# Mixture of graph experts on one core: scatters that add in the DMA, half tiles and one-hots moved in the count stage, front reordered

## The diff under test

Four things are changed.
- The steps of the second layer scatter with `compute_op=add` into `out`. `gather_prev`, `add_prev` and the buffer `prev` are gone. ScalarE's relu now releases the scatter; a scatter waits for the one before it.
- Of the half tiles of the count stage, three more come just ahead of group 4 and three more just ahead of group 16; the others are spread over the groups, so their number is the same. `w0_max` and what follows it move by a group or two.
- One-hots are built three groups ahead instead of two (four buffers as before).
- In the front, the gate products of tiles 0 to 7 come before the last tile's transposes, those of tiles 8 and 9 after the first six half tiles; the last tile's high part comes before the fp16 copy of the first weights; `edge_columns` comes before `wr_low(0)`, and its second part, now `edge_checks`, after it.

```diff
--- before
+++ after
...
@@ -57,6 +58,9 @@
     ACT_TILES = range(NT - 4, NT - 1)
 
     AHEAD = 6
+    MORE, MORE_AT = 3, (4, 16)
+
+    LEAD = 3
     L0 = FC * len(NC)
     KT = E * NT
     NS = (TOP_K * N + E * (P - 1)) // P
@@ -118,7 +122,6 @@
         ones_row = at("ones_row", 185920, [1, P], F32)
         bound = at("bound", 186432, [1, 8], F32)
         Rout = at("Rout", 190016, [P, 3, D], F32)
-        prev = at("prev", 190016, [P, 2, D], F32)
         upper32 = at("upper32", 190016, [P, P], F32)
         b1r = at("b1r", 196160, [P, 2, D], F32)
         dst_c = at("dst_c", 200256, [EP, CH, G], F32)
@@ -256,7 +259,7 @@
                  "mean_ready dev_ready absB_ready ct_ps ct_evac ct_stored wl_hi wl_lo w1max w1max_T w1row w1all w1scale "
                  "w1_hi w1_lo wins_ready rank_ps slots_ready eidx_ready tab_scat tab_in pre_ready nodes_ready "
                  "l0_full l0_sum l0_hi l0_lo b0_scaled h_stored c_ps csel0_ready csel1_ready h_ps "
-                 "hsel_ready r_biased a_full a_hi a_lo at_ps agT_hi agT_lo z_full z_read relu_ready res_ready "
+                 "hsel_ready r_biased a_full a_hi a_lo at_ps agT_hi agT_lo z_full z_read res_ready "
                  "cr_ps cr_ready rest_ps rest_evac pre_ready2 upper_ready").split()
         S = {n: sem(n) for n in names}
         r_stored = [sem(f"r_stored{k}") for k in range(3)]
@@ -268,7 +271,6 @@
         b1_in = [sem(f"b1_in{k}") for k in range(2)]
         ctg_in = [sem(f"ctg_in{k}") for k in range(2)]
         hg_in = [sem(f"hg_in{k}") for k in range(2)]
-        prev_in = [sem(f"prev_in{k}") for k in range(2)]
         res_out = [sem(f"res_out{k}") for k in range(2)]
         ctr_in = sem("ctr_in")
         x_in = [sem(f"x_in{j}") for j in range(NT // 2)]
@@ -315,7 +317,9 @@
         UNITS = 2 * KT
 
         def units_by(g):
-            return AHEAD + (g + 1) * (UNITS - AHEAD) // G
+
+            more = sum(MORE for k in MORE_AT if g >= k)
+            return AHEAD + more + (g + 1) * (UNITS - AHEAD - MORE * len(MORE_AT)) // G
 
         def tiles_by(g):
             return units_by(g) // 2
@@ -513,19 +517,12 @@
                     in_offset=bass.IndirectOffsetOnAxis(ap=tab[:, i, 0:1], axis=0),
                     bounds_check=N - 1, oob_is_err=False).then_inc(ctr_in, 16)
 
-            def gather_prev(i):
-                nc.gpsimd.indirect_dma_start(
-                    out=prev[:, i % 2, :], out_offset=None, in_=out,
-                    in_offset=bass.IndirectOffsetOnAxis(ap=tab[:, i, 2:3], axis=0),
-                    bounds_check=N - 1, oob_is_err=False).then_inc(prev_in[i % 2], 16)
-
             with pool.If(need_slow != 0):
                 pool.wait_ge(S["l0_full"], KT)
                 gather_rest(0)
             pool.wait_ge(S["c_ps"], 1)
             gather_ct(2)
             pool.wait_ge(S["out_init"], 16)
-            gather_prev(0)
             pool.wait_ge(S["h_stored"], 16 * KT)
             gather_h(0)
             gather_h(1)
@@ -542,14 +539,16 @@
                     if i + 1 < NS:
                         pool.wait_ge(S["cr_ps"], i + 1)
                         gather_rest(i + 1)
+
                 pool.wait_ge(S["res_ready"], i + 1)
+                if i >= 1:
+                    pool.wait_ge(res_out[(i - 1) % 2], 16 * ((i - 1) // 2 + 1))
                 nc.gpsimd.indirect_dma_start(
                     out=out, out_offset=bass.IndirectOffsetOnAxis(ap=tab[:, i, 2:3], axis=0),
                     in_=tb[:, i % 2, :], in_offset=None,
-                    bounds_check=N - 1, oob_is_err=False).then_inc(res_out[i % 2], 16)
-                pool.wait_ge(res_out[i % 2], 16 * (i // 2 + 1))
-                if i + 1 < NS:
-                    gather_prev(i + 1)
+                    bounds_check=N - 1, oob_is_err=False, compute_op=ALU.add).then_inc(res_out[i % 2], 16)
+            for q in range(2):
+                pool.wait_ge(res_out[q], 16 * ((NS - 1 - q) // 2 + 1))
 
 
         @block.scalar
@@ -625,11 +624,13 @@
 
             high_parts(0)
             for t in range(NT):
-                if t + 1 < NT:
+                if t + 1 < NT - 1:
                     high_parts(t + 1)
                 if t == 2:
                     second_rows()
                 halves_T(t)
+                if t == NT - 3:
+                    high_parts(NT - 1)
                 if t == 6:
                     gate_high()
                 if t == 7:
@@ -654,13 +655,13 @@
             act.wait_ge(S["upper_ready"], 1)
             need_slow = act.value_load(flag_i[:], min_val=0, max_val=1)
             with act.If(need_slow == 0):
-                source_rows(0)
-                source_rows(1)
+                for g in range(LEAD):
+                    source_rows(g)
                 for g in range(G):
-                    if g + 2 < G:
-                        source_rows(g + 2)
-                    if g in (4, 15, 31):
-                        wr_high(1 + (4, 15, 31).index(g))
+                    if g + LEAD < G:
+                        source_rows(g + LEAD)
+                    if g in (4, 16, 31):
+                        wr_high(1 + (4, 16, 31).index(g))
             with act.Else():
                 for e in range(1, E):
                     wr_high(e)
@@ -726,7 +727,7 @@
             def relu(i):
                 act.wait_ge(S["z_read"], i + 1)
                 nc.scalar.activation(tb[:, i % 2, :], tb[:, i % 2, :], ACT.Relu, scale=gate_of[:, i:i + 1]
-                                     ).then_inc(S["relu_ready"], 1)
+                                     ).then_inc(S["res_ready"], 1)
 
             for i in range(NS):
                 with act.If(need_slow != 0):
@@ -852,6 +853,7 @@
                 link(ins)
                 V.tensor_tensor(col_c[:], col_c[:], row[0:EP, 0:1, :].to_broadcast([EP, CH, G]), ALU.subtract)
 
+            def edge_checks():
                 mn, mx = row[0:1, 0, :], row[0:1, 1, :]
                 for q, w in enumerate(SPANS):
                     gs = slice(q * QG, (q + 1) * QG)
@@ -1021,8 +1023,9 @@
                 if t == 7:
                     w0_scales(0)
                     gate_low()
+            edge_columns()
             wr_low(0)
-            edge_columns()
+            edge_checks()
             scale_b0(0)
 
             dve.wait_ge(S["C_zero"], 16)
@@ -1052,19 +1055,19 @@
 
             links_before = chain[0]
             with dve.If(need_slow == 0):
-                hots(0)
-                hots(1)
+                for g in range(LEAD):
+                    hots(g)
                 r_out(0)
                 for g in range(G):
-                    if g in (1, 12, 26):
-                        w0_max(1 + (1, 12, 26).index(g))
-                    if g in (3, 14, 28):
-                        w0_scales(1 + (3, 14, 28).index(g))
-                    if g in (6, 17, 33):
-                        wr_low(1 + (6, 17, 33).index(g))
-                        scale_b0(1 + (6, 17, 33).index(g))
-                    if g + 2 < G:
-                        hots(g + 2)
+                    if g in (1, 13, 26):
+                        w0_max(1 + (1, 13, 26).index(g))
+                    if g in (3, 15, 28):
+                        w0_scales(1 + (3, 15, 28).index(g))
+                    if g in (6, 18, 33):
+                        wr_low(1 + (6, 18, 33).index(g))
+                        scale_b0(1 + (6, 18, 33).index(g))
+                    if g + LEAD < G:
+                        hots(g + LEAD)
                     add_counts(g)
                     for r in range(tiles_by(g - 1) if g else 1, tiles_by(g)):
                         r_out(r)
@@ -1277,20 +1280,12 @@
                 V.scalar_tensor_tensor(out=tb[:, i % 2, :], in0=ps_a[i % 2][:], scalar=sc[:, ALPHA, bass.ds(e_i, 1)],
                                        in1=b1r[:, i % 2, :], op0=ALU.mult, op1=ALU.add).then_inc(S["z_read"], 1)
 
-            def add_prev(i):
-                dve.wait_ge(S["relu_ready"], i + 1)
-                dve.wait_ge(prev_in[i % 2], 16 * (i // 2 + 1))
-                V.tensor_tensor(tb[:, i % 2, :], tb[:, i % 2, :], prev[:, i % 2, :], ALU.add
-                                ).then_inc(S["res_ready"], 1)
-
             for i in range(NS):
                 if i >= 1:
                     z_out(i - 1)
                 dve.wait_ge(S["a_hi"], i + 1)
                 V.scalar_tensor_tensor(out=ahl[:, 1, :], in0=ring[0][:], scalar=inv_of[:, i:i + 1], in1=ahl[:, 0, :],
                                        op0=ALU.mult, op1=ALU.subtract).then_inc(S["a_lo"], 1)
-                if i >= 1:
-                    add_prev(i - 1)
                 dve.wait_ge(S["at_ps"], i + 1)
                 V.tensor_copy(agT[:, 1, :, :].rearrange("p c n -> p (c n)"), ps_t[1][:, 0:D]
                               ).then_inc(S["agT_lo"], 1)
@@ -1303,7 +1298,6 @@
                 if i in (2, 3):
                     w1_low(E - 1, i - 2)
             z_out(NS - 1)
-            add_prev(NS - 1)
 
 
         @block.tensor
@@ -1344,9 +1338,10 @@
```

(12 more changed lines are left out.)

## What the kernel has to compute

```python
h = maximum(layernorm(x), 0)                       # 1250 nodes x 512; 40000 edges (src, dst), sorted by dst
gates = softmax(h @ gate_W + gate_b)               # 4 experts
top_v, top_i = top_k(gates, 2)
inv_deg = where(deg > 0, 1 / maximum(deg, 1), 0)   # deg: edges that end in a node
for e in range(4):
    z = h
    for l in range(2):
        aggr = segment_sum(z[src], dst) * inv_deg
        z = relu(aggr @ Wl[e, l] + bl[e, l] + z @ Wr[e, l])
    expert_outs.append(z)
out = sum over the two chosen experts of (their z at the node) * top_v
return x + out
```

## Baseline

| | before |
|---|---|
| median of 3 runs | 657.67 us (655.71 to 657.7) |
| profiled execution: its own time | 657.25 us |
| profiled execution: span of the trace | 655.5 us |
| TensorE busy | 590.5 us, 90% of the span |
| VectorE busy | 410.5 us, 63% |
| ScalarE busy | 292.6 us, 45% |
| GpSimd busy | 137.5 us, 21% |
| granted TensorE clock, mean | 0.978 of full |
| the front (inputs, layernorm, transposes) | up to about 47 us |
| the count stage | 47 to 214 us |
| the 23 steps of the second layer | about 384 us to the end |

### Its profile

One profiled execution on the slowest core, in us unless ns is written; L12 is line 12 of the kernel. 1 busy time (PEld: TensorE's weight loads), 2 busy tenths in 40 slices (PEclk: granted clock), 3 DMA queues, 4 the chain that ended last, 5 costly groups with the idle time before them and its releaser, 6 DMA issues.

```text
span 655.5 us, 10906 instructions
## 1 busy us (share of the span) xinstructions
PE 590.5 (90%) x3489; PEld 309.0 (47%) x3489; DVE 410.5 (63%) x985; ACT 292.6 (45%) x573; POOL 137.5 (21%) x152
## 2 busy tenths in 40 slices
PE   2377979799999899999999999999999999999990
PEld 2243535445544456644444444554555554555440
DVE  7877999999987768659897663452424242424230
ACT  5657989999983045433523322322222222222220
POOL 2010000000000103830200212434343434343311
PEclk9999999899999889999999999999999999999996
DMA  8846525142111992467673742434433434433410
GB/s 261 266 137 229 191 77 197 49 153 101 61 65 67 299 306 78 151 195 229 225 249 117 260 140 75 120 134 124 133 107 119 121 134 119 135 107 118 121 45 6
DMA packets 44612, 95.43 MB, mean 146 GB/s; under 512 B 11678, under 2 KB 11678, under 8 KB 44480
## 3 DMA queue, kind: packets, MB, share of 16 engines
q1 hardware_dynamic: 31104, 49.64, 23.0%
q0 software_dynamic: 13440, 44.87, 21.4%
HBM read 63.43 MB, written 32.45 MB: 146 GB/s over the span
## 4 chain that ended last, share of the span: by engine, by line
PE 72%; DVE 12%; DMA 5%; issue 5%; ACT 4%; DVEq 1%; POOL 0%; SPq 0%; POOLq 0%; ACTq 0%
PE ring L1614 14%; PE ps_a L1576 9%; PE ps_a L1568 9%; PE ps_z L1369 7%; PE ring L1538 6%; PE ring L1353 6%; PE ring L1471 5%; PE ps_a L1369 4%; PE ps_a L1538 3%; DVE hotA L1033 2%; PE ring L1511 2%; DMA W32b<-in_L_gnn_Wr_dram 2%; PE ps_z L1550 2%; DMA W<-in_L_gnn_Wr_dram 1%; DVE inv_bc L1106 1%
## 5 line engine op out<-in xcount | busy, mean ns | idle before, releaser
L644 ACT ACTIVATE zt<-iota,nslo_c 125x128 f16<-125x128 f16 x288 | 90.3, 387 | 12.3 <-PE ring L1353 6.5
L1614 PE MATMUL ring<-h,csel 128*128 (+1 forms) x396 | 89.1, 379 | 0.0
L1369 PE MATMUL ps_z<-Wr,hT 128*128 128x512 f16 (+1 forms) x312 | 77.4, 389 | 0.2 <-DVE Rout L942 0.2
L1290 DVE SCALAR_TENSOR_TENSOR ahl<-ring,tab,ahl 128x512 f16<-128x512 f32 x23 | 17.3, 751 | 92.4 <-ACT ahl L742 92.4
L1033 DVE TENSOR_SCALAR hotA<-iota,col_c 125x160 f16<-125x160 f16 (+3 forms) x320 | 73.8, 300 | 0.5 <-issue 0.5
L1353 PE MATMUL ring<-hotA,hotB 125*128 125x160 f16 (+3 forms) x320 | 54.4, 301 | 14.4 <-DVE hotA L1033 8.5
L1576 PE MATMUL ps_a<-W,agT 128*128 x276 | 65.0, 386 | 1.6 <-ACT agT L745 1.6
L1568 PE MATMUL ps_a<-W,hsel 128*128 x276 | 63.4, 379 | 0.9 <-DVE hsel L1269 0.9
L1614 PEld LDWEIGHTS ring<-h,csel 128*128 128x128 f16 (+1 forms) x396 | 38.8, 98 | 45.7
L1538 PE MATMUL ring<-W0ab,aT 128*128 128x512 f16 (+1 forms) x264 | 58.1, 379 | 0.0
L728 ACT ACTIVATE tb<-tb,tab 128x512 f32<-128x512 f32 x23 | 16.6, 721 | 79.7 <-DVE tb L1277 79.7
(11 more groups left out here) (270 smaller groups left out, 874.8 us busy)
## 6 DMA issues: line engine op xcount, KB each, us to landing
W<-in_L_gnn_Wl_dram POOLq DMA_DIRECT2D x10, 1024.0 KB, 6.4
R_dram<-Rout SPq DMA_DIRECT2D x36, 256.0 KB
H_dram<-h SPq DMA_DIRECT2D x36, 256.0 KB
W<-in_L_gnn_Wr_dram POOLq DMA_DIRECT2D x6, 1024.0 KB, 9.5
b1r<-in_L_gnn_bl_dram SPq DMA_DIRECT2D x23, 256.0 KB, 3.7
h<-R_dram SPq DMA_DIRECT2D x4, 1024.0 KB
h<-R_dram SPq DMA_DIRECT2D x3, 1280.0 KB, 12.4
C<-C SPq DMA_DIRECT2D x1, 2925.0 KB, 12.7
```

What stands on the lines that cost most here:

```text
L644: nc.scalar.activation(absB[:, g % 2, c, :], iota16[0:EP, 0:P], ACT.Abs, bias=nslo_c[:, c, g:g + 1]).then_inc(S["absB_ready"], 1)
L1369: mm = T.matmul(ps_r[r % 3][0:ROWS[t], :], hT[:, b, f, t * P:t * P + ROWS[t]], Wr16[:, e % 2, a, f, :], start=(f == 0 and n == 0), stop=(f ...
L1614: mm = T.matmul(ring[0][:], columns_of(i)[0:ROWS[s], s, :], hrow(s, b), start=False, stop=(s == NT - 1 and b == 1))
```

## Expected

VectorE bounds the count stage's first half and TensorE its second; -4.5 (half tiles), -1.5 (front and third group), -1.6 (last step) and +1.0 (adding scatter) make -6.6 us from 657.7, so 651.1 us, range 647 to 656.5.

## Measured

Change in run time: -1.0%.

| | before | after |
|---|---|---|
| median | 657.68 us (655.71 to 658.07, 4 runs) | 650.71 us (649.38 to 651.38, 4 runs) |
| ratio, 95% interval | | 0.9897 (0.9872 to 0.9923) |
| profiled execution, own time / span | 657.25 / 655.5 us | 649.38 / 647.7 us |
| count stage ends (VectorE's mark) | 213.71 us | 207.83 us |
| last step's relu ends | 642.34 us | 636.77 us |

The kernel is faster by 1.0%, 7.0 us. In the profiled execution, which is the fastest of the four, the gain comes in two places: the count stage ends 5.9 us earlier, and from the last relu to the end of the span it takes 10.9 us instead of 13.2 us. Between the two the gain moved by a few tenths only, to 5.6 us. One trace is one execution, though: a later one of the same kernel ended the stage 4.9 us and the last relu 3.3 us earlier than the trace of before.

A forecast was written before the change was run, and what follows sets the result against it.

The forecast's parts named there:

- six half tiles moved into TensorE's pauses: Count stage: 8.8 us of TensorE's work moves into 8.5 us of idle time, about two thirds allowed by VectorE, -4.5 us.
- the front and a third group of one-hots together: Before the first count: VectorE works in waits of 2.64 and 4.59 us; about 1.5 us reaches the stage's end.
- the addition that leaves the last step: Second layer's last step: gather and addition leave TensorE's chain, from 642.34 to 643.94 us, so 1.6 us goes.
- a slower landing of an adding scatter: End of the kernel: an adding scatter must read as well as write, so 1 us is taken back.
- The failed step: Count stage: six half tiles move from the full second half into the two pauses of the first, giving -4.5 us.
- The mechanism: Count stage: six half tiles, 8.8 us of TensorE's work, leave the full half for its two pauses at the weight maxima.
- VectorE as the limit: Count stage: VectorE's spare time, 12% of a stretch, allows about two thirds of the moved work.
- a kernel in which the stage gains nothing: Count stage: VectorE limits the whole stage, so no change would come, about 656.5 us.
- the pay-back: End of the kernel: 1 us taken back because an adding scatter must read as well as write.
- The feared case: Second layer: adding scatters outlast a step and hold up TensorE, 1 us in each of 23 steps, about 674 us.

## Looking back

### Why the prediction was right in its sum and wrong in its terms

The forecast was 651.1 us, from four terms: -4.5 us for six half tiles moved into TensorE's pauses, -1.5 us for the front and a third group of one-hots together, -1.6 us for the addition that leaves the last step, and +1.0 us for a slower landing of an adding scatter. The measured time is 650.71 us. Adding the parts one after the other gave these medians: scatters 657.89 to 655.86 us, front to 655.15 us, third group of one-hots to 650.3 us (ten runs), moved half tiles to 650.71 us (ten runs). That the sum came out within half a microsecond is luck: one term was far too large, one far too small, and the 1.0 us taken back was not needed.

**The main cause is the third group of one-hots, with the weight maxima that moved one group later beside it, and not the moved half tiles.** With it, and the half tiles left even, the kernel took 650.60 us and again 650.12 us, no more than the whole change; with the half tiles moved, two groups ahead and the maxima in their old place it took 652.47 us; with neither 655.15 us. The count stage ended at 214.35 us with neither, 211.77 us with the half tiles, 210.08 us with the third group and 207.83 us with both. The failed step is the one that moved six half tiles out of the full half and gave them 4.5 us: only three left it, and they gave 2.7 us with two groups ahead and nothing that can be seen on top of the third group. Beside it the third group was named only as something that fits into a wait before the first count, and shared 1.5 us with the front, where it brought 4.9 us, the later maxima included.

**What the third group does.** When VectorE takes the maxima of a weight (4.41 us, and 0.68 us for the bias), it builds no one-hots, and TensorE runs on what is ready. With two groups ready it waited 3.90 us in the second pause; with three it ran one count and one half tile more and waited 2.70 us (3.34 us in a second trace). In the first pause the wait fell from 3.48 to 1.67 us, but VectorE, which has no time to spare there, came to the 12th group no more than 0.2 us earlier, and TensorE waited 1.88 us for it further on. So the gain isn't the shorter wait itself: TensorE enters the full half with one more group's count and one more half tile already done. VectorE's work is the same, only done earlier, and the first piece of it before the first count: with the third group alone it was busy 10.00, 10.00 and 10.00 us in the three stretches of ten from 146 us, with neither part 10.00, 9.05 and 9.95 us. In the trace with the third group alone, the 34th group was 2.2 us earlier than with neither, and the 30 groups behind it took 67.96 us for 70.02 us, with 192 matmuls of half tiles for 198.

**What came with the third group.** The kernels with the third group also take the maxima of the second weight one group later. In its old place VectorE waited for that weight's transfer: 0.47 us in the kernel before, 1.31 us with the scatters alone, 1.22 us with neither part and 1.25 us with the half tiles moved. In its new place it didn't wait in any of four traces. With neither part and with the third group alone, VectorE's 12th addition to C came at 82.89 and 82.75 us and its 14th at 92.11 and 90.79 us, so about 1.2 us of the 4.3 us by which the stage ended earlier arises at this place. No run has the third group with the maxima in their old place, so what the lead gives by itself is not shown; the other 3 us arise elsewhere in the stage.

**What the moved half tiles do.** The mechanism was half right. They take work from the full half, but not six of them: the change spreads the others over all 64 groups, so the first half gives up three itself. The last 30 groups had 180 matmuls of half tiles for 198 with two groups ahead and took 66.3 us for 70.0 us, and 174 for 192 with three ahead and took 64.4 us for 68.0 us. So 4.4 us of work left, not 8.8 us. And the moved ones go into the pause only as far as there are output banks: three, which VectorE empties, and VectorE is the engine that is away in the pause. In the changed kernel TensorE ran two half tiles there and then waited 4.08 us for VectorE's `Rout`, with 5.92 us of ten busy against 5.19 before, at a granted clock of 0.83 for 1.00. The rest of them delays the first half of the stage: its first 34 groups took 87.7 us for 84.8 us, and 87.3 us for 85.5 us in a second pair of traces. Net the stage ended 2.25 and 1.83 us earlier in the two pairs, but 1.55 us of the 2.25 us was there at the first group, ahead of every moved half tile. From the first group to the last the moved half tiles saved 0.7 and 1.7 us, and 2.1 us with two groups ahead. In time this isn't seen: at the last relu the lead was 1.0 us in one pair and -1.3 us in the other, given back in a wait for a second-layer weight's maxima and in 24 matmuls behind it that took 7.04 us for 5.35 us, and in the second pair also 1.0 us in 20 matmuls of the first aggregation (6.40 for 5.38 us). That the moved half tiles cause the slower matmuls is not shown. Ten runs of each kernel have medians of 650.71 and 650.3 us, so no gain is seen, but they spread over 4.0 and 6.5 us, and a gain of 1 us can't be ruled out.

**VectorE as the limit was right.** The forecast took only two thirds of the moved work since VectorE had 12% to spare. In the changed kernel VectorE is busy 10.00 of 10 us in each of the five stretches from 146 to 196 us, and TensorE too: both are full there. The forecast also named about 656.5 us for a kernel in which the stage gains nothing. Its own terms for the last step, 1.6 us less and 1.0 us more, give 657.1 us; with the scatters alone 655.86 us was measured.

**The front was worth little.** Its part of the 1.5 us wasn't sized by itself. With the front and the scatters the kernel took 655.15 us, with the scatters alone 655.86 us, and the intervals overlap; the stage ended no earlier (214.35 and 214.09 us). TensorE starts its half tiles 1.3 us earlier, but 0.71 us of gate products moved behind them, and the first 36 matmuls took 9.3 to 10.7 us from trace to trace. They start slowly; that the clock is the reason is read from their durations alone, since the profile's granted clock is 1.00 there. The Trainium skill says in "TensorE: Matmul & The Clock Gate" (Part 1: The HAM clock gate) that an array that has been idle starts at 1.2 GHz, that activity releases it to 2.4 GHz, and that the number of slow matmuls varies from run to run. The traces agree: the first 12 matmuls took 4.27 us in one execution and 5.30 us in another of the same kernel, and 12 such matmuls took 2.75 us later in the stage.

**The last step was right, the pay-back was not.** Addition and wait for the gathered rows left the chain: relu to scatter 2.58 us before, 0.79 us after. With the scatters alone the kernel took 655.86 us for 657.89 us, 2.0 us less, and the span from the last relu's end was 2.2 us shorter; the forecast had 0.6 us net. An adding scatter does land later (median 4.8 us after its issue, 2.8 us for the plain one) and is longer on GpSimd (1.62 us for 1.03 us), but the 1.0 us for it was not to be seen at the end: from the start of the last scatter to the end of the span it is 10.1 us, 10.6 us before. What makes up the 8.6 us between the last scatter's instruction and the end of the span isn't shown by the rows.

**The feared case did not come.** An adding scatter that lasts longer than a step would have slowed all 23. It lands in at most 5.3 us, GpSimd's idle time ahead of 21 of the 23 scatters ended with the relu and ahead of none with another scatter, and 21 steps of the changed kernel, from the start of the second to the start of the last, took 230.01 us, as before the change, 10.95 us each:

```profile
394.63 3.89 PE ring L1614 x18
...
624.64 3.89 PE ring L1614 x18
```

The Trainium skill, "DMA: Bandwidth & Descriptors" (Rules for kernel authors), says that an accumulating DMA reads its destination and writes it later with nothing held in between, so that another access of the same bytes has to wait for its semaphore. That is the wait of a scatter for the one before it in this change. It costs nothing here, since a landing of 4.8 us fits into 10.95 us; no run here shows what happens without the wait.

### What to carry to other kernels

When a producer engine has long tasks of its own, first ask how far ahead it may build: here one more group in buffers that were there already, with a long task moved one group later, gave 4.9 of some 7 us and left nothing measurable for the work moved in the consumer. Moving such a task can itself save a wait, here for a weight still on its way, so change the two one at a time. Work moved into the consumer's pause must also have somewhere to put its results; if the absent engine is the one that empties the output banks, only as many pieces fit as there are free banks. Count where moved work comes from: taken evenly from all groups, only half of it came out of the half that was full. And measure the parts alone before crediting them: a right sum can hold two wrong terms.

### What was not expected of the hardware

The same program's traces differ by the clock's luck after a short wait. 24 matmuls of 128x512 took 5.35 us after waits of 1.3 to 1.4 us in five traces and after one of 1.72 us, and 7.04 us after waits of 1.64 and 1.96 us, the granted clock being 0.50 for 2 us or more of the 7. A gain of 2 us in a stage can vanish that way behind it, so a stage's end in one trace and the kernel's time must both be looked at.

An adding scatter of 128 rows of 2 KB costs 2.0 us more until it has landed than a plain one (4.8 for 2.8 us, medians of 23) and 0.6 us more of GpSimd's time (1.62 for 1.03 us).
